# Hashed attention stage: the sixteen-corner sums split between GpSimd and VectorE, and turned features written in place

## What was changed

GpSimd adds the upper eight corners of each softmax to the lower eight, into the tile that held the copied features (`core.xnf`, two halves of 512 columns), before it weighs the unit; VectorE sums the eight columns left. The copy of the turned features goes straight into `x_feat`, so that `xnf` and its transfer are no longer needed there; the counts of the stores' semaphores follow.

```diff
+        halved = sem("halved")
...
+        halves = core.xnf[:].rearrange("p u (a r) -> p u a r", r=8)
...
+                def halve_corners(unit):
+                    pool.wait_ge(corner_exp, unit + 1)
+                    if unit >= 2:
+                        pool.wait_ge(corner_rec, unit - 1)
+                    tile = corner[:, unit % UNITS].rearrange("p (a r) -> p a r", r=16)
+                    pool.tensor_tensor(halves[:, unit % 2], tile[:, :, 0:8], tile[:, :, 8:16], ALU.add).then_inc(halved, 1)
...
                 for n, step in sections:
                     if unit_last(n, step) is not None:
+                        halve_corners(unit_last(n, step))
                         weigh_corners(unit_last(n, step))
                     if step == 0 and is_seq(n + 1):
                         key_heads(n + 1)
...
                 def store(g):
                     act.wait_ge(frame.turned, g + 1)
-                    if g >= 2:
-                        act.wait_ge(x_stored[g % 2], 32 * (g // 2))
-                    act.copy(core.xnf[:, g % 2, :], bank[:, 0, :]).then_inc(frame.turned_out, 1)
+                    act.wait_ge(xg_in[g % 2], 16 * (g // 2 + 1))
+                    act.copy(core.x_feat[:, g * GT:(g + 1) * GT], bank[:, 0, :]).then_inc(frame.turned_out, 1)
                     act.dma_start(core.x_tok[:, g * TILES:(g + 1) * TILES, :], core.xn[:, g % 2]).then_inc(x_stored[g % 2], 16)
-                    act.wait_ge(frame.turned_out, g + 1)
-                    act.dma_start(core.x_feat[:, g * GT:(g + 1) * GT], core.xnf[:, g % 2, :]).then_inc(x_stored[g % 2], 16)
...
                 def corner_sums(unit):
-                    dve.wait_ge(corner_exp, unit + 1)
+                    dve.wait_ge(halved, unit + 1)
                     if unit >= 2:
                         dve.wait_ge(weighted, unit - 1)
-                    steps.link(dve.tensor_reduce(csum[:, unit % 2, :], corner[:, unit % UNITS].rearrange("p (a r) -> p a r", r=16),
-                                                 AX_X, ALU.add))
+                    steps.link(dve.tensor_reduce(csum[:, unit % 2, :], halves[:, unit % 2], AX_X, ALU.add))
                     dve.reciprocal(csum[:, unit % 2, :], csum[:, unit % 2, :]).then_inc(corner_rec, 1)
...
                 def norm(g):
...
-                        dve.wait_ge(x_stored[g % 2], 32 * (g // 2))
+                        dve.wait_ge(x_stored[g % 2], 16 * (g // 2))
```

More of the change, by code:

```diff
@@ L1792, in _ @@
                 for u in range(2):
-                    act.wait_ge(x_stored[u], 32 * (groups // 2))
+                    act.wait_ge(x_stored[u], 16 * (groups // 2))
             @block.vector
```

## What the kernel has to compute

```python
def _L3_attn_ref(x, Wq, Wk, Wv, Wo, bo, planes_T, protos_T, logit_temp):
    ...
    Q, K, V = (heads(Wq), heads(Wk), heads(Wv))
    scale = jnp.clip(jnp.exp(logit_temp), 0.01, 20.0)
    projK = jnp.einsum('bhtd,dp->bhtp', K, planes_T).reshape(Bx, H, Tx, l_tables, k_bits)
    logitsK = jnp.einsum('bhtlk,kr->bhtlr', jnp.tanh(projK) / scale, protos_T)
    probsK = jax.nn.softmax(logitsK, axis=-1).reshape(Bx, H, Tx, s)      # over r = 16 corners
    bucket_K = jnp.einsum('bhts,bhtd->bhsd', probsK, K)
    bucket_V = jnp.einsum('bhts,bhtd->bhsd', probsK, V)
    scores = jnp.einsum('bhtd,bhsd->bhts', Q, bucket_K) / jnp.sqrt(jnp.float32(dim))
    attn = jax.nn.softmax(scores, axis=-1)
    out = jnp.einsum('bhts,bhsd->bhtd', attn, bucket_V)
    ...
x = _layernorm(x + _L3_attn_ref(x, ...), axis=-1)
```

## Baseline

| what | value |
|---|---|
| time, median of 3 runs | 2616.26 us (2607.69 to 2620.06) |
| the profiled execution, its own time | 2625.17 us |
| its span in the profile | 2623.4 us |
| busy over the span: PE, DVE, ACT, POOL | 80%, 56%, 31%, 25% |
| hashed stage, 2050 to 2100 us: PE, DVE, ACT, POOL busy | 41.18, 47.77, 22.36, 22.56 of 50 us |
| granted clock in the same stretch | 0.94 |
| GpSimd weighting of a unit (L1428) | 64 times 1932 ns, 123.6 us |
| VectorE reciprocal of a unit (L1841) | 64 times 553 ns, 35.4 us |

### One profiled run, no edit

One profiled execution on the slowest core, in us unless ns is written; L12 is line 12 of the kernel. 1 busy time (PEld: TensorE's weight loads), 2 busy tenths in 40 slices (PEclk: granted clock), 3 DMA queues, 4 the chain that ended last, 5 costly groups with the idle time before them and its releaser, 6 DMA issues. The chain is left out here.

```text
span 2623.4 us, 50722 instructions
## 1 busy us (share of the span) xinstructions
PE 2095.3 (80%) x20612; PEld 1661.2 (63%) x20612; DVE 1481.0 (56%) x3570; ACT 815.6 (31%) x1312; POOL 645.6 (25%) x821
## 2 busy tenths in 40 slices
PE   4788786899977998869999793196887877668887
PEld 2565564788865666658888573064666655456776
DVE  3545644555544444546667476824899998333333
ACT  0333333322222333332222220022344444243443
POOL 0444443111011221111212134501444434100000
PEclk7989988999988999979999886597689998779999
DMA  4000000000010000000000101321000000000000
GB/s 126 6 17 18 34 14 28 2 1 1 1 45 30 16 20 34 18 25 1 1 1 1 45 1 65 96 80 48 5 10 18 18 26 18 21 25 24 13 24 20
DMA packets 34601, 65.36 MB, mean 25 GB/s; under 512 B 5312, under 2 KB 10955, under 8 KB 33358
## 3 DMA queue, kind: packets, MB, share of 16 engines
q1 hardware_dynamic: 20942, 43.39, 4.8%
q10 hardware_dynamic: 13440, 18.88, 2.0%
HBM read 22.41 MB, written 2.10 MB: 9 GB/s over the span
## 5 line engine op out<-in xcount | busy, mean ns | idle before, releaser
L1189 DVE TENSOR_REDUCE a_smax<-bank 128x2 f32<-128x320 f32 (+2 forms) x512 | 232.5, 518 | 237.8 <-PE bank L926 237.8
L542 DVE TENSOR_TENSOR m_hid<-m_silu,bank 128x512 f32<-128x512 f32 x256 | 176.0, 688 | 235.5 <-PE bank L375 171.1
L441 ACT ACTIVATE m_silu<-bank 128x512 f32<-128x512 f32 x256 | 153.3, 599 | 434.4 <-PE bank L375 434.4
L1078 ACT ACTIVATE a_prob<-bank 128x768 f32<-128x768 f32 (+1 forms) x256 | 179.9, 755 | 348.3 <-PE bank L961 348.2
L384 PEld LDWEIGHTS bank<-wide,m_hid 128*128 128x128 f32 x2048 | 265.4, 191 | 19.0 <-DVE m_hid L542 1.2
L384 PE MATMUL bank<-wide,m_hid 128*128 128x128 f32 x2048 | 270.9, 275 | 0.3 <-DVE m_hid L542 0.2
L373 PE MATMUL bank<-m_x_hi,m_w_hi 128*128 128x512 f32 x512 | 223.2, 436 | 8.7 <-DVE m_w_lo L533 8.7
L374 PE MATMUL bank<-m_x_lo,m_w_hi 128*128 128x512 f32 x512 | 202.2, 395 | 0.0
L375 PE MATMUL bank<-m_x_hi,m_w_lo 128*128 128x512 f32 x512 | 201.6, 394 | 0.0
L955 PE MATMUL bank<-a_qf,a_kz 32*128 32x160 f32 (+2 forms) x2048 | 132.4, 348 | 66.5 <-DVE a_smax L1189 62.4
L1428 POOL TENSOR_TENSOR a_corner<-a_corner,a_csum 128x1024 f32<-128x1024 f32 x64 | 123.6, 1932 | 249.2 <-DVE a_csum L1841 249.2
(11 more groups left out here) (393 smaller groups left out, 4386.1 us busy)
## 6 DMA issues: line engine op xcount, KB each, us to landing
xg<-x_feat SPq DMA_DIRECT2D x40, 256.0 KB, 2.4
xr<-x_tok SPq DMA_DIRECT2D x40, 256.0 KB, 2.4
x_tok<-xn ACTq DMA_DIRECT2D x32, 256.0 KB, 2.4
x_feat<-xnf ACTq DMA_DIRECT2D x32, 256.0 KB, 2.5
wide<-in_m_w SPq DMA_DIRECT2D x6, 1024.0 KB, 6.8
f_wst<-in_f_up SPq DMA_DIRECT2D x9, 512.0 KB, 4.0
f_wst<-in_f_down SPq DMA_DIRECT2D x9, 512.0 KB, 4.9
wide<-in_f_h SPq DMA_DIRECT2D x2, 1024.0 KB, 7.6
```

The source lines that it names most:

```text
L441: act.activation(silu[:, k % 2, :], bank[:, UP1 + k % 2, :], ACT.Silu).then_inc(silu_done, 1)
L542: dve.tensor_tensor(hid[:, k % 2, :], silu[:, k % 2, :], bank[:, UP3 + k % 2, :], ALU.mult).then_inc(hid_done, 1)
L1078: act.activation(prob[:, pair % 4, :, 0:nk], bank[:, b:b + 2, 0:nk], ACT.Exp).then_inc(expd, 1)
L1189: last = dve.tensor_reduce(smax[:, s, qt, h:h + 5:4], bank[:, b:b + 2, c:c + keys], AX_X, ALU.max)
```

## Forecast, written ahead of the run

The prediction took VectorE to set the hashed stage's pace. A loss of 1.3 us over 16 sequences gave 21 us, less 9 us of idle time given back: net 12 us slower, 2628 us, range 2606 to 2646.

## Timing with the edit

Slower: a run takes 0.68% more time than it did.

| what | before | after |
|---|---|---|
| time, median | 2616.26 us (5 runs) | 2631.33 us (5 runs, 2629.04 to 2636.8) |
| ratio | | 1.0068, interval 1.0045 to 1.0091 |
| profiled execution, its own time and span | 2625.17, 2623.4 us | 2629.42, 2627.4 us |
| hashed stage, from the making of `planes_bd` to the first cast of the next phase | 1805.4 to 2307.5: 502.1 us | 1798.9 to 2311.4: 512.5 us |
| VectorE busy, GpSimd busy, whole span | 1481.0, 645.6 us | 1450.7, 726.1 us |

The kernel became 15 us slower between the medians, and 12 to 24 us by the interval of the ratio.

A forecast was written before the change was run, and what follows sets the result against it.

The forecast's parts named there:

- VectorE sets the pace of the hashed stage: Hashed stage, about 1815 to 2230 us: the 64 sums never wait, VectorE idles little for TensorE, so its time counts.
- The sizes of the operations: Per unit, halving VectorE's sum saves 0.53 us, 34 us over 64 units; GpSimd's added addition takes 1265 ns.
- the store in place, under 1 us: Copy of turned features: a transfer and its wait leave ScalarE; only the phase's last store is in view, under 1 us.
- Waits of 3.2 us with masking in the way and 0.9 us without: VectorE's sums in odd steps wait for GpSimd's addition: 3.2 us behind weighting and masking, 0.9 us behind weighting; even steps none.
- The total of the waits: Hashed stage, per sequence: 4.1 us of waits added against 2.1 saved, 2.0 us slower where VectorE has no other wait.
- a net loss of 1.3 us a sequence: Hashed stage: 1.3 us taken as the mean of 16 sequences, giving 21 us of loss.
- 0.7 us even where the new wait overlaps one for TensorE's logits: Sequences where VectorE already waited for TensorE's logits in the same step: the waits overlap, about 0.7 us of loss remain.
- The second failing step: VectorE's idle time for TensorE before the maxima, at most 40 us: TensorE's lead gives back 9 us.

## Afterwards

### Why the forecast of a small loss held, and which of its terms did not

The change shortened VectorE's sum over 16 corners to one over 8, and put an addition on GpSimd between the exponential and the sum. The kernel went from 2616.26 to 2631.33 us, ratio 1.0068 (1.0045 to 1.0091). The main cause is the place of the addition in GpSimd's list: it stood behind the weighting of the last unit (1.93 us) and, once a sequence, the masking of keys (2.35 us), and VectorE's sum waited 29.3 us for it. With the addition one step earlier, ahead of the weighting, and all work the same, those waits are 0.0 and the kernel takes 2598.42 us, ratio 0.992 (0.9896 to 0.9945).

VectorE sets the pace of the hashed stage, so that its time counts: right, for about two thirds of it. With the shorter sum alone, and no addition, the kernel took 2596.39 us, ratio 0.9913: 23 us for 34 us of work (20 us between the medians). The rest turned into waits for TensorE.

The sizes of the operations, 0.53 us saved a unit and 1265 ns for an addition: right. The short sum took 680 ns in place of 1209, the addition 1262.

The other part of the change, the store in place, under 1 us: nothing was seen of it. Alone it gave 2619.17 us, ratio 0.9999 (0.9983 to 1.0014).

Waits of 3.2 us with masking in the way and 0.9 us without: right in mechanism and near the longest waits that were seen, but far above the usual one. The longest wait was 3.3 us. Fourteen sums had the masking ahead of their addition; twelve of them waited, 21.5 us together, 1.5 us as the mean of the fourteen. The other eleven waits were of up to 0.9 us, 7.8 us together; three of them, 2.2 us, fell into the even steps of the first sequences, where none was forecast. With the masking moved behind the addition only waits of up to 0.9 us were left, 6.5 us in sum, and the kernel took 2609.46 us.

The total of the waits was a step that failed. The forecast took a net loss of 1.3 us a sequence, and 0.7 us even where the new wait overlaps one for TensorE's logits, a figure that no row gave. A net loss of 1.3 us after 2.1 us saved means 3.4 us of waits, 55 us over 16 sequences; 29.3 us were measured, in 23 of 64 sums, 1.8 us a sequence. In 13 of the 14 steps with the masking ahead VectorE had already stood for TensorE's logits, 0.2 to 3.0 us, while GpSimd worked through its list; in the one without such a stand the wait was 3.3 us, and in one with 3.0 us it was 0.2 us. In five of the other odd steps the norm's scalings filled the time instead. By the waits alone the change would have gained: 29.3 against 33.9 us saved.

The second failing step had the wrong sign: 9 us were to come back from VectorE's idle time for TensorE. That time grew, from 42.3 to 50.3 us before the two kinds of maxima. Two things can have fed it, and no run keeps them apart. A late VectorE makes TensorE late (TensorE's waits for VectorE grew from 77.1 to 84.9 us), which can hand the delay on in a later step. And a VectorE that is done sooner with its sum stands longer for the logits: with the short sum and no late addition this idle time was 58 us. A term of 4.8 us was missing altogether: the norm's 24 scalings took 19.4 us in place of 14.6.

The sum as measured, in the profiled executions: -33.9 us for the sums, +29.3 for their waits, +8.0 for waits for TensorE, +4.8 for the norm, +8.2 us. The stage by its marks is 10.4 us longer. The same sum for the kernel with the addition first is -34.1 + 0 + 15.7 + 0 = -18.4 us, and its stage is 20.9 us shorter; for the one with only the masking moved it is -34.0 + 6.5 + 13.3 + 4.8 = -9.4 us, and its stage is 10.6 us shorter. Two misses of opposite sign, 26 us too much of waits and 17 us wrong in what TensorE gives back, left the forecast of 2628 us near 2631. That the total came so near is luck; the direction rests on the right mechanism. What stays open is the difference between 10.4 us in one pair of profiles and 15 us between medians. A second profile with the old sums took 501.3 us for the stage in place of 502.1, so the stage before is steady. The stage of the changed kernel was profiled once, and began at a granted clock of 0.74 where the five other profiles have 0.57 to 0.60; what that was worth was not tested.

### What to carry to other kernels

GpSimd was 25% busy over the span and 45% in the stage that the change touches, and neither share told what the move would cost. Before work moves to such an engine, look at its list: what stands ahead of the new operation, and is that released only by the engine that will wait? Here GpSimd's weighting started when VectorE's reciprocal ended, so everything behind it was late for VectorE's next sum, and one operation moved forward in that list was worth 33 us between the medians. An operation that feeds the pacing engine belongs in the list as soon as its input is there, ahead of work that nobody waits for yet.

### What the runs showed of the hardware

The norm's scaling of 128 x 128 from and to on-chip memory takes longer when an operation of GpSimd runs beside it. Kernel after, timeline:

```profile
2099.56 0.55 DVE L1847 RECIPROCAL a_csum<-a_csum 128x64 f32<-128x64 f32 x1
2100.03 3.66 DVE L1901 TENSOR_SCALAR xn<-acc,meanvar,rstd 128x128 f32<-128x128 f32 x4
2100.20 1.93 POOL L1437 TENSOR_TENSOR a_corner<-a_corner,a_csum 128x1024 f32<-128x1024 f32 x1 [3.61 <-DVE a_csum L1847]
2102.08 1.27 POOL L1432 TENSOR_TENSOR xnf<-a_corner 128x512 f32<-128x512 f32 x1
```

Four scalings take 3.66 us and end 0.3 us after GpSimd's second operation. In the kernel before, four took 2.69 us beside one weighting alone, and 1.10 us with GpSimd idle:

```profile
2052.65 2.69 DVE L1895 TENSOR_SCALAR xn<-acc,meanvar,rstd 128x128 f32<-128x128 f32 x4
...
2246.99 1.10 DVE L1895 TENSOR_SCALAR xn<-acc,meanvar,rstd 128x128 f32<-128x128 f32 x4
```

The longest single scaling of the stage took 2.02 us in either kernel, about one weighting (1.93 us). VectorE's subtraction of the maxima took 1224 to 1226 ns each time in the kernel before, whatever GpSimd did. The Trainium skill, page "SBUF — State Buffer", section "Who interferes with whom", says that a VectorE scaling in its two-port mode and GpSimd block each other for a whole instruction, while a VectorE instruction with at most one input there, outside that mode, does not contend. The trace agrees on both: mean 868 ns a scaling in place of 666, and an unchanged subtraction (1223 to 1225 ns after), which reads one of its inputs from the accumulator banks. In the kernel with the addition first the scalings were as before, 17.7 us for 32, with the same work on GpSimd, so where GpSimd's work falls decides this cost too.
